# Query and key stacks fetched for a pair of batches at once, and the attention iterations written out

## The edit

Each stack buffer now holds a pair of batches: 354 keys and 369 queries per head and row (the 15 beyond are the overhang of the second batch's last tile, which is 64 wide) where it held 177 and 192. The two buffers take turns by iteration and no longer by batch. A pair is loaded with the same 16 transfers that one batch took, so 128 of them are issued instead of 256 over the kernel. The stacks of batches 0 and 1 are read while the projection runs; those of batches 2 and 3 behind the wait for all stores of the projection; then, in iteration `it`, those of iteration `it + 1`, once the scores of iteration `it - 1` are done. The scores read the second batch at an offset of 177 columns. The engine loop is gone on all engines: the 8 iterations are written out, with constants in place of register addresses and semaphore values.

```diff
-def looped(eng, body):
-
-    body(0, True, False)
-    with eng.Fori(1, NIT - 1, 1) as it:
-        body(it, False, False)
-    body(NIT - 1, False, True)
+def unrolled(body):
+
+    for it in range(NIT):
+        body(it, it == 0, it == NIT - 1)
...
-            q_st[u], o = carve(area_a, o, [128, H, QW], BF16)
-            k_st[u], o = carve(area_a, o, [128, H, N], BF16)
+            q_st[u], o = carve(area_a, o, [128, H, N + QW], BF16)
+            k_st[u], o = carve(area_a, o, [128, H, 2 * N], BF16)
...
             def stacks(u, tok, slots=range(8)):
                 for s in slots:
                     rows = slice(16 * s, 16 * s + 16)
-                    load(q_st[u][rows], parts_dram[Q_PART[s], 0:C, bass.ds(tok, QW)]
+                    load(q_st[u][rows], parts_dram[Q_PART[s], 0:C, tok:tok + N + QW]
                          .rearrange("(h d) n -> d h n", d=D), stack_in[u])
-                    load(k_st[u][rows], parts_dram[K_PART[s], C:2 * C, bass.ds(tok, N)]
+                    load(k_st[u][rows], parts_dram[K_PART[s], C:2 * C, tok:tok + 2 * N]
                          .rearrange("(h d) n -> d h n", d=D), stack_in[u])
...
-            stacks(1, N)
-
             for u in range(2):
                 sp.wait_ge(parts_stored[u], 48 * NBLK // 2)
             sp.wait_ge(pad_stored, 16 * 9)
+            stacks(1, 2 * N)
...
                     wait(sp, v_mm, 2 * it + u - 1)
-                    wait(sp, s_mm, PER * it + PAIRS * (u - 1))
                     load(hn_b[u][:], hn[:, :, bass.ds(tok, QW)], hnb_in[u])
-                    stacks(u, tok)
-
-            looped(sp, loads)
+                if not last:
+                    sp.wait_ge(s_mm, PER * it)
+                    stacks((it + 1) % 2, (it + 1) * 2 * N)
+
+            unrolled(loads)
...
                 def scores(k):
-                    h, u = 2 * (k % PAIRS), k // PAIRS % 2
-                    if k % PAIRS == 0:
-
-                        pe.wait_ge(stack_in[u], it * 256 + 256 * (k // PAIRS // 2 + 1))
+                    h, both = 2 * (k % PAIRS), it + k // PER
+                    u, at = both % 2, N * (k // PAIRS % 2)
+                    if k % PER == 0:
+
+                        pe.wait_ge(stack_in[u], 256 * (both // 2 + 1))
...
-                        last = mm(bank[2][64 * e:64 * e + 64, 0:N], q_st[u][:, h + e, 128:QW],
-                                  k_st[u][:, h + e, :], start=True, stop=True)
+                        last = mm(bank[2][64 * e:64 * e + 64, 0:N], q_st[u][:, h + e, at + 128:at + QW],
+                                  k_st[u][:, h + e, at:at + N], start=True, stop=True)
...
-            looped(pe, attention)
+            unrolled(attention)
```

More of the change, by code:

```diff
@@ L667, in scores @@
                     o = bank[k % 2]
-                    mm(o[:, 0:N], q_st[u][:, h, 0:128], k_st[u][:, h, :], start=True, stop=True)
-                    mm(o[:, N:N + REST], q_st[u][:, h + 1, 0:128], k_st[u][:, h + 1, 128:N], start=True, stop=True)
-                    mm(o[:, N + REST:2 * N], q_st[u][:, h + 1, 0:128], k_st[u][:, h + 1, 0:128],
+                    mm(o[:, 0:N], q_st[u][:, h, at:at + 128], k_st[u][:, h, at:at + N], start=True, stop=True)
+                    mm(o[:, N:N + REST], q_st[u][:, h + 1, at:at + 128], k_st[u][:, h + 1, at + 128:at + N], start=True, stop=True)
+                    mm(o[:, N + REST:2 * N], q_st[u][:, h + 1, at:at + 128], k_st[u][:, h + 1, at:at + 128],
                        start=True, stop=True).then_inc(s_mm, 1)
@@ L947, in attention @@
                         exp1(s + 2, (0, 1)).then_inc(exp1_a, 1)
-            looped(act, attention)
+            unrolled(attention)
             def features(n):
@@ L1214, in attention @@
                         add_out((s - 10) // PAIRS)
-            looped(dve, attention)
+            unrolled(attention)
             def choose(n):
@@ L1488, in attention @@
                         split_chunk(NIT - 3 + j)
-            looped(pool, attention)
+            unrolled(attention)
             def scatter_tokens(n):
```

## The computation

```python
def attention(x, w_qkv, w_out, b_out):          # x: 16 x 177 x 192
    qkv = einsum('bnc,fc->bnf', x, w_qkv).reshape(B, N, 3, 12, 16)
    q, k, v = transpose(qkv, (2, 0, 3, 1, 4))
    att = softmax(einsum('bhxd,bhyd->bhxy', q, k) * SCALE)
    att = softmax(att * mask)                   # mask: 0.5 where x % 44 == y % 44, else 1
    out = einsum('bhxy,bhyd->bhxd', att, v)
    return einsum('bnc,oc->bno', out.transpose(0, 2, 1, 3).reshape(B, N, C), w_out) + b_out
```

## The kernel as it stood

| | before |
|---|---|
| median of 3 runs | 565.43 us (564.04 to 567.51) |
| the profiled execution's own time | 565.67 us |
| its span | 563.8 us |
| TensorE (matmul) busy | 453.5 us, 80% |
| VectorE busy | 385.9 us, 68% |
| ScalarE busy | 315.8 us, 56% |
| granted TensorE clock, mean | 0.888 |
| DMA queue of the loads and stores | 87092 packets, 52.66 MB, 61.3% of 16 engines' span |
| attention (first scores to the last) | 82.5 to 313.9 us |

### Its profile

One profiled execution on the slowest core, in us unless ns is written; L12 is line 12 of the kernel. 1 busy time (PEld: TensorE's weight loads), 2 busy tenths in 40 slices (PEclk: granted clock), 3 DMA queues, 4 the chain that ended last, 5 costly groups with the idle time before them and its releaser, 6 DMA issues.

```text
span 563.8 us, 13587 instructions
## 1 busy us (share of the span) xinstructions
PE 453.5 (80%) x4006; PEld 361.2 (64%) x4006; DVE 385.9 (68%) x1330; ACT 315.8 (56%) x1134; POOL 214.8 (38%) x266
## 2 busy tenths in 40 slices
PE   6969856799999999999999874566138999992880
PEld 3445424688787878787877753342138999992880
DVE  3466646588989898999989756663726887781370
ACT  0216557599898989898978631110117777740140
POOL 6025540011313131313133426776702666665182
PEclk9979988799999999999999977665559999998895
DMA  8402999989899999999994003232543444432721
GB/s 285 103 2 77 214 198 153 112 83 114 91 110 94 106 97 102 92 109 91 123 101 124 2 29 111 85 102 89 149 104 80 141 126 139 140 94 90 282 85 71
DMA packets 92701, 63.45 MB, mean 113 GB/s; under 512 B 59640, under 2 KB 87854, under 8 KB 92462
## 3 DMA queue, kind: packets, MB, share of 16 engines
q1 hardware_dynamic: 87092, 52.66, 61.3%
q0 software_dynamic: 5568, 10.30, 5.4%
HBM read 37.51 MB, written 20.79 MB: 103 GB/s over the span
## 4 chain that ended last, share of the span: by engine, by line
PE 52%; DVE 12%; DMA 9%; issue 9%; POOL 8%; SPq 7%; ACT 2%; POOLq 0%; DVEq 0%; ACTq 0%
SPq L372 7%; PE bank L827 7%; PE bank L816 6%; DMA area_a<-qk_parts 6%; PE bank L742 3%; PE bank L509 3%; PE bank L619 3%; POOL area_b L1442 3%; DVE area_d L1170 2%; PE bank L701 2%; PE bank L663 2%; PE bank L668 2%; PE bank L679 2%; POOL x_slots L1502 1%; PE bank L704 1%
## 5 line engine op out<-in xcount | busy, mean ns | idle before, releaser
L909 ACT ACTIVATE area_d<-bank,neg_max 128x177 f32<-128x177 f32 x288 | 116.9, 417 | 30.7 <-DVE neg_max L1153 29.4
L1170 DVE SCALAR_TENSOR_TENSOR area_d<-area_d,rsum,late 128x177 f32<-128x177 f32 x288 | 105.0, 419 | 0.1
L1477 POOL TENSOR_TENSOR rsum_rep<-rsum,one 128x256 f32<-128x256 f32 x48 | 29.4, 612 | 185.6 <-DVE rsum L1179 182.5
L1515 POOL DMA_INDIRECT y_tokens<-area_c,dest_i x60 | 57.5, 959 | 51.8 <-DVE area_c L1376 34.3
L909 ACT ACTIVATION_READ_ACCUMULATOR area_d<-bank,neg_max 128x1 f32 x288 | 61.0, 212 | 0.0
L1502 POOL DMA_INDIRECT x_slots<-x,row_i x46 | 46.3, 1007 | 20.8 <-issue 12.4
L916 ACT ACTIVATE area_d<-bank 128x369 f32<-128x369 f32 x96 | 45.8, 477 | 3.5 <-PE bank L686 2.9
L1158 DVE TENSOR_REDUCE neg_max<-bank 128x2 f32<-128x354 f32 x96 | 47.6, 496 | 0.0
L1153 DVE TENSOR_REDUCE neg_max<-bank 128x1 f32<-128x177 f32 x96 | 32.4, 337 | 19.3 <-PE bank L663 18.8
L827 PE MATMUL bank<-w_up,area_c 128*128 x240 | 43.9, 327 | 0.3 <-ACT area_c L992 0.3
L816 PE MATMUL bank<-x_hi,slot_w 128*128 128x256 f32 x180 | 42.3, 311 | 0.3 <-DVE x_lo L1364 0.3
(11 more groups left out here) (191 smaller groups left out, 1251.2 us busy)
## 6 DMA issues: line engine op xcount, KB each, us to landing
area_a<-qk_parts SPq DMA_DIRECT2D x128, 72.0 KB, 5.1
area_a<-qk_parts SPq DMA_DIRECT2D x128, 66.4 KB, 5.5
qk_parts<-area_b SPq DMA_DIRECT2D x18, 354.0 KB, 4.9
x_rows<-x_slots SPq DMA_DIRECT2D x30, 193.0 KB, 2.5
area_c<-y_tokens SPq DMA_DIRECT2D x8, 384.0 KB, 5.8
area_a<-in_x_patch SPq DMA_DIRECT2D x6, 392.0 KB, 4.9
hn_b<-area_h SPq DMA_DIRECT2D x16, 144.0 KB, 2.6
x<-x SPq DMA_DIRECT2D x5, 384.0 KB, 3.0
```

The costliest lines, as they stand in the source:

```text
L909: ins = fn(e1[k % 2][:, w, :], src[w], ACT.Exp, bias=neg_max[k % 2][:, w:w + 1], accum_out=sum1[k % 2][:, w:w + 1])
L1170: ins = v.scalar_tensor_tensor(out=att[k % 2][:, at:at + N], in0=e1[k % 2][:, w, :], scalar=rsum1[k % 2][:, w:w + 1], in1=mask[:], op0=ALU ...
L1515: pool.indirect_dma_start(out=y_dram[:, :], out_offset=bass.IndirectOffsetOnAxis(ap=dest_i[:, i, h:h + 1], axis=0), in_=y_slot[i % YBUF][: ...
```

## On the chip

Slower: a run takes 7.8% more time than it did.

| | before | after |
|---|---|---|
| median | 565.3 us (564.04 to 567.51, 4 runs) | 609.13 us (605.65 to 614.41, 4 runs) |
| ratio after to before | | 1.078, 95% interval 1.069 to 1.087 |
| span of the profiled execution | 563.8 us | 606.3 us |
| first scores of the attention | 82.47 us | 93.76 us |
| end of the attention (first transposes, L597 and L595, of the second norm) | 319.53 us | 359.64 us |

What follows compares the result with a forecast made beforehand. TensorE was taken to bound the attention, running almost without a gap from 82.5 to 314 us, its stops held by stack loads. 565.4 - 6.75 - 4.2 + 1.5 = 556 us; 551 to 562 us eight times in ten.

Steps and rivals of the forecast that it cites:

- Step 1: Start of attention: TensorE's 6.75 us idle for batch 1's stacks goes, as they load with batch 0's during the projection.
- Step 2: First pair's load during the projection: 700 to 740 byte packets cost about the same as half-size ones; 1.5 us charged.
- the forecast's own case for slower: Packets twice as long take twice the time: 12 us more in the projection, about 571 us; slower by over 1%: 0.05.
- Step 3: Attention iterations: the longer half, 14.38 us, waits for stacks and falls to 13.78; 0.6 us in each of about seven, 4.2 us.
- Step 4: Attention loop: its register arithmetic and branches hide behind TensorE, so writing it out is worth little; no term in the sum.
- Step 5: Pair 1's stacks, needed some 14 us after the stop that goes, land just in time; nothing charged.

## Looking back

### Why the prediction was wrong

**What was measured, and its main cause.** The kernel went from 565.3 to 609.1 us, 8% slower, where 556 us had been forecast. The main cause is that TensorE ran out of instructions eight times in the attention, 23.2 us in all, because its instruction fetches came late while the long backlog of pair loads was under way; the lower clock behind the stops cost some 14 us more. It takes pair loads and code that TensorE runs for the first time, and writing out makes every iteration such code. Four kernels show it (times over that of the kernel before):

| stacks loaded | attention in loops | attention written out |
|---|---|---|
| one batch at a time | 1 | 1.006 |
| a pair, 16 transfers at once | 1.041 | 1.078 |
| a pair, at most 4 transfers under way | | 1.012 |

Written out alone, the kernel fetched the same 33 packets of instructions and had no stop. With pair loads and loops there were three stops, 11.35 us (2.55, 4.37 and 4.43), all in code that ran for the first time, and none once the loop repeated. With pair loads and the attention written out there were eight. In that kernel each stop ended 1.3 to 2.1 us after a 16 KB packet on TensorE's instruction queue had arrived. The same written-out kernel without the later stack loads had one, and with at most four stack transfers under way none in the middle of a group of matmuls: 570.7 us for 609.1 (1.2% above the kernel before, so without the stops too the change does not pay). What stood behind a load shows the backlog: a chunk of weights landed 13.9 us after its issue in the kernel after, 5.4 us in the kernel before and 4.3 us in the one with at most four transfers under way.

**The account of the spans**, 606.3 - 563.8 = 42.5 us: first scores later, 11.3 (82.47 to 93.76 us); batch 1's stop gone, -6.75; the eight stops, 23.2; the rest of the attention, 12.4; behind the attention, 2.4. The 12.4 us is a remainder: the attention took 265.9 us for 237.1 before, 28.8 more, and 28.8 + 6.75 - 23.2 is 12.4. It is the clock behind the stops. A batch with a stop of 2.89 us took 18.37 us for 13.78, so 1.7 us beyond the stop, and behind the longest stop the granted clock was 0.50, the 1.2 GHz level, for 3.6 us. Taken in this way for all eight stops the excess is about 14.6 us; 1.3 us of short waits for stacks, which the kernel before had in its later batches, are gone, and that leaves 13.3 us, within 1 us of the remainder.

**Step 1, the stop of 6.75 us ahead of batch 1's first scores goes, as its stacks come with batch 0's: right.** TensorE no longer waited there.

**Step 2, a stack packet of 700 to 740 bytes costs about what one of half the size does, so 1.5 us at the start: wrong, and the largest error among the terms that the sum had; 11.3 us were measured.** Where only stacks moved, packets of 385 bytes took 84 ns and packets of 670 bytes 123 ns, 97 and 103 GB/s: a stack load takes the time of its bytes. The 944-byte store packets that had been taken as evidence go from 128 partitions of SBUF to DRAM; a stack transfer goes the other way, into 16. The doubled first load delayed the start twice. The stores that share the engines with it took 10.5 us to land where 5.1 (medians of those issued from 55 to 94 us), so TensorE was through with the projection 8.0 us later (84.97 for 76.95 us); and its own last part landed 8.8 us after that, where before TensorE had waited 5.5 us for VectorE. 8.0 + 8.8 - 5.5 is the 11.3 us by which first scores came late, close to the 12 us of the forecast's own case for slower. Taking batch 1's columns out of that load brought first scores back by 9.3 us, in two kernels that both had at most four later transfers under way. The Trainium skill's page "SBUF — State Buffer", section "Door 1: The DMA port swizzle", says that DMA bandwidth depends on how many of the 16 SBUF ports a transfer's partitions reach, four neighbours sharing one. Sixteen neighbouring partitions reach 4 of 16 ports; with the 435 GB/s that the page gives for all, that would be an estimated 109 GB/s, which the trace's 97 and 103 GB/s agree with, though no run here changed the number of partitions.

**Step 3, the longer half of an iteration (from one value projection to the next), 14.38 for 13.78 us, is a wait for stacks and goes, 4.2 us in all: wrong.** The kernel after has halves of 14.38 us in which TensorE waits for no stack, for instance from 284.36 to 298.74 us, and the same kernel without the stack loads of batches 4 to 15 goes on alternating between 13.78 and 14.37 to 14.38 us to the end. All that stacks did add to the later halves of the kernel before was 1.3 us, in four waits. A likely cause of the 0.6 us stands in the timelines of VectorE and GpSimd of the kernel after:

```profile
258.96 1.02 DVE L1169 SCALAR_TENSOR_TENSOR area_d<-area_d,rsum,late 128x177 f32<-128x177 f32 x3
...
295.43 1.88 DVE L1169 SCALAR_TENSOR_TENSOR area_d<-area_d,rsum,late 128x177 f32<-128x177 f32 x3
```

```profile
295.05 0.61 POOL L1447 TENSOR_TENSOR wd<-area_c,one 128x256 fp32r<-128x256 f32 x1
295.62 0.71 POOL L1448 TENSOR_TENSOR wd<-area_c,one 128x256 fp32r<-128x256 f32 x1
```

Once an iteration GpSimd splits a chunk of expert weights, and the three VectorE instructions that run at that moment take 1.88 us where they take 1.02 otherwise. That delay is in the kernel before as well. No run moved the weight split, so that it makes the 0.6 us is read from the traces and not tried. By the Trainium skill's "SBUF — State Buffer", section "SBUF: two separate sides", a VectorE instruction with two inputs in SBUF and a GpSimd instruction that reads SBUF lock each other out of one pair of ports; the two timelines agree. The prediction had seen a stack load on the chain of waits just ahead of the long half and taken the neighbour for the cause.

**Step 4, the loop hides behind TensorE and writing it out is worth little, so nothing in the sum: right alone, wrong in this change, and the error that made the kernel slower.** Alone it cost 0.6%. On top of pair loads it cost 3.5% (1.0779 over 1.0411). Together with the stops that pair loads bring even in loops, the sum had zero where 23.2 us of stops and some 14 us of lower clock were measured. The prediction weighed the two parts of the change apart and never asked what a fetch of instructions would meet on the DMA engines. The Trainium skill's "Runtime: NRT & Kernel Launch", section "Instruction fetch mechanics", describes a FIFO refilled in 16 KiB blocks, the crossing of which it calls mostly hidden, and says that kernels prefer full unrolling where possible. The 33 packets of 0.54 MB agree with the block size. That the fetch is hidden agrees with the written-out kernel with single-batch loads, and not with the pair loads, where eight stops of 1.7 to 5.1 us were measured.

**Step 5, the stacks of the second pair of batches (pair 1) land just in time and cost nothing: right by luck.** In the kernel after they landed at 124.7 us, and pair 1's first scores came at 125.69 us without a wait, but only because a stop of 2.83 us for instructions (to 121.17 us) and a granted clock of 0.72 in the 3.8 us behind it had held TensorE back. With at most four transfers under way there was no such stop, they landed at 125.1 us, hardly later, and TensorE waited for them for 4.2 us.

**What stays open.** Once it moved, an instruction packet of TensorE was no slower in the kernel after than in the one that was only written out: from 100 to 320 us 1.56 us (0.8% of 16 engines' 220 us, 18 packets) and 1.60 us (1.0%, 22 packets). So what made them late lies ahead of their moving, and what it is isn't shown. What is shown is that the stops come with the backlog and go when at most four of the transfers are under way. The 2.4 us behind the attention has no cause found.

### What to carry to other kernels

Straight-line code and deep bursts of transfers share the DMA engines: before writing a loop out, look at how long a small transfer issued behind the largest burst takes to land (here 5.4 us was harmless and 13.9 us was not), and cap the number of transfers under way. Larger packets did not help here, as the rate per byte stayed; compare GB/s of the same transfer in a stretch by itself before counting on them. A stop in the middle of a group of matmuls, ended by "issue", is no semaphore wait; look for an instruction packet that lands just ahead of its end. At the head of a group "issue" proves nothing: the 4.2 us that TensorE waited for pair 1's stacks in the kernel with at most four transfers under way stand as issue too. And when one stop goes, look for the wait that it had hidden.

### What the runs showed of the hardware that was not expected

- TensorE stopped 1.7 to 5.1 us at a time for instructions, eight times in 266 us, with 33 instruction packets over the whole kernel; a loop body of one or of two iterations ran again without new fetches by TensorE (no packet of q8 from 150 to 300 us in the kernel before, none from 200 to 314 us in the one with two iterations in the body).
- Halving the number of stack packets at equal bytes moved the rate from 97 to 103 GB/s only.
- A burst of 16 transfers of some 135 KB made a 64 KB transfer behind it take 13.9 us, and holding the burst to four at a time 4.3 us, with no loss in the steady attention (the two batches of an iteration took 13.79 and 14.38 us, where the kernel before took 13.78 and 14.38 without its short waits for stacks).
